# A new order at the start of a three-layer cross network: block 0's shifts first, first products and first weight sum earlier, fewer filler products

### What does this kernel compute?

```
# x0: (512, 39, 16); f0: (39*39, 128); f1, f2: (128*39, 128)
xk = x0
for W in (f0, f1, f2):
    z = einsum('bfd,bgd->bfgd', x0, xk).reshape(b, f * g, d)
    xk = einsum('bpd,pm->bmd', z, W)
    outs.append(xk)
return sum(concatenate(outs, axis=1), axis=-1)      # (512, 384)
```

### What does the change do?

The selecting matmuls of block 0 and then those of block 1 come in plain order, so the first five are t = -1 to 3 of block 0, and block 1's unshifted rows come ninth. The fillers at the start go from 50 to 40, and the 16 in the middle are gone. DVE makes the first two rests, then two products, then the other two rests. ACT converts the first three groups of w1 before block 1's `base`. POOL adds the first weight pair before the last selection tiles.

```diff
--- before.py
+++ after.py
@@ -59,13 +59,14 @@
 V_OPS = [sum(PIECES[i][1] for _, i in V_STEPS[:k]) for k in range(len(V_STEPS) + 1)]
 RING = 3
 W2_LOADS = [(i, min(i + 2, NG)) for i in range(0, NG, 2)]
-WARM, WARM_MID, WARM_LAST, WARM_COLS = 50, 16, 40, 128
-
-
-SHIFTED = [(0, -1), (0, 0), (0, 1), (1, -1)] + [(0, t) for t in range(2, PT)] + [(1, t) for t in range(PT)]
+WARM, WARM_LAST, WARM_COLS = 40, 40, 128
+
+
+SHIFTED = [(0, t) for t in range(-1, PT)] + [(1, t) for t in range(-1, PT)]
 SHIFT_AT = {item: u for u, item in enumerate(SHIFTED)}
 AHEAD = 5
 SEL_PARTS = [(-1, 0), (0, 1), (1, 4), (4, PT)]
+SYM_AFTER = [[], [], [0], [1, 2, 3]]
 X_PARTS = [(0, SEL + N // 2), (SEL + N // 2, SEL + N)]
 X1L_AT = {(1, 1): 1}
 Y1_AT = {(2, 1): 1}
@@ -336,7 +337,6 @@
             keep_warm(vbank[0], WARM)
             for item in SHIFTED[:AHEAD]:
                 shift(*item)
-            keep_warm(Sbank, WARM_MID)
             todo = SHIFTED[AHEAD:]
             for k in range(NB):
                 for t in range(PT):
@@ -422,8 +422,10 @@
             act.wait_ge(x_loaded[1], 16)
             head_x(2)
             head_x(3)
+            for i in range(3):
+                head_w1(i)
             copy_base(1)
-            for i in range(8):
+            for i in range(3, 8):
                 head_w1(i)
             head_x1(0)
             head_w1(8)
@@ -515,11 +517,15 @@
 
             dve.memset(xhl[F // 32 * 32:REST_ROW, :].bitcast(F32), 0.0).then_inc(gap_ready, 1)
             dve.memset(sel[F // 32 * 32:REST_ROW, :, :].bitcast(F32), 0.0).then_inc(gap_ready, 1)
-            for part in range(HEADS):
-                if part % 2 == 0:
-                    dve.wait_ge(x_loaded[part // 2], 16)
-                rest_x(part)
-            for t in range(PT):
+            dve.wait_ge(x_loaded[0], 16)
+            rest_x(0)
+            rest_x(1)
+            products(0, 0)
+            products(0, 1)
+            dve.wait_ge(x_loaded[1], 16)
+            rest_x(2)
+            rest_x(3)
+            for t in range(2, PT):
                 products(0, t)
             for t in range(4):
                 products(1, t)
@@ -588,12 +594,15 @@
             for part, (t0, t1) in enumerate(SEL_PARTS):
                 if part:
                     pool.wait_ge(sel_ready, 2 * part)
+                if part > 1 and SYM_AFTER[part - 1]:
+                    pool.wait_ge(w0sym_ready, 1)
                 pool.tensor_copy(sel_out(0, t0, t1), sel_in(t0, t1)).then_inc(sel_ready, 1)
                 pool.wait_ge(sel_ready, 2 * part + 1)
                 pool.tensor_copy(sel_out(REST_ROW, t0, t1), sel_in(t0, t1)).then_inc(sel_ready, 1)
-            pool.wait_ge(sel_ready, 2 * len(SEL_PARTS))
-            for part in range(len(W0_PARTS)):
-                symmetrise(part)
+                if part:
+                    pool.wait_ge(sel_ready, 2 * part + 2)
+                    for k in SYM_AFTER[part]:
+                        symmetrise(k)
             for i in range(NG):
                 rest_w1(i)
             for j in range(TILES):
```

### What does the profiler show before the change?

How to read it: one execution, slowest core, us unless ns; L and a number is a source line. 1 busy time by engine, 2 the same in 40 slices (tenths; PEclk the granted TensorE clock), 3 DMA queues, 4 the chain that set the end, 5 groups by cost and what they waited for, 6 DMA issues and landing times.

```text
span 96.8 us, 1765 instructions; the slowest of 8 cores (93.4 to 96.8 us)
## 1 busy us (share of the span) xinstructions
PE 89.8 (93%) x564; PEld 69.3 (72%) x564; DVE 67.6 (70%) x216; ACT 50.7 (52%) x159; POOL 64.4 (67%) x74
## 2 busy tenths in 40 slices
PE   5991999999999999999999999999999999999770
PEld 5971745544478888888888888888879888879450
DVE  5327625568518999799798699699692659999112
ACT  4422686060068658658658658658654465950210
POOL 1289799997003888968968968968868084698100
PEclk9999589999999999999999999999999999999999
DMA  2999999999950000000000000000000000000000
GB/s 37 197 229 265 294 322 333 316 312 350 323 195 6 0 3 0 0 3 14 7 0 3 0 0 0 0 0 0 3 0 7 0 0 7 0 3 7 0 14 7
DMA packets 3521, 7.88 MB, mean 81 GB/s; under 512 B 682, under 2 KB 1130, under 8 KB 3384
## 3 DMA queue, kind: packets, MB, share of 16 engines
q1 hardware_dynamic: 3460, 7.69, 26.9%
q10 hardware_dynamic: 52, 0.08, 0.3%
HBM read 7.67 MB, written 0.10 MB: 80 GB/s over the span
## 4 chain that ended last, share of the span: by engine, by line
PE 80%; POOL 6%; DVE 6%; ACT 3%; issue 2%; POOLq 1%; DVEq 0%; ACTq 0%
PE vbank L293 8%; PE vbank L295 8%; PE vbank L294 7%; PE l1bank L263 7%; PE sbank L291 7%; PE sbank L290 7%; PE sbank L289 7%; PE Sbank L263 6%; PE vbank L317 6%; PE l1bank L331 5%; POOL prod L564 4%; DVE acc L503 3%; PE Sbank L311 2%; PE sbank L254 2%; PE vbank L254 2%
## 5 line engine op out<-in xcount | busy, mean ns | idle before, releaser
L503 DVE SCALAR_TENSOR_TENSOR acc<-vbank,xcol,acc 128x128 f32<-128x128 f32 x168 | 46.0, 344 | 8.0 <-PE vbank L295 7.8
L408 ACT ACTIVATE prod<-sbank,xcol 128x128 f32<-128x128 f32 x128 | 36.3, 370 | 19.1 <-PE sbank L291 18.8
L564 POOL TENSOR_TENSOR prod<-prod,prod 128x512 f32<-128x512 f32 x24 | 31.0, 1291 | 12.8 <-ACT prod L408 10.0
L293 PE MATMUL vbank<-w1h,x1l 128*128 128x512 f32 (+1 forms) x37 | 15.8, 427 | 0.0
L295 PE MATMUL vbank<-w1l,x1h 128*128 128x512 f32 (+1 forms) x37 | 14.1, 381 | 0.0
L294 PE MATMUL vbank<-w1h,x1h 128*128 128x512 f32 (+1 forms) x37 | 14.1, 380 | 0.0
L554 POOL TENSOR_TENSOR w1l<-w1raw,w1h 128x512 fp32r<-128x512 f32 (+1 forms) x10 | 12.2, 1252 | 0.8 <-ACT w1h L364 0.8
L289 PE MATMUL sbank<-w1h,x1h 128*128 128x512 f32 x29 | 11.7, 404 | 0.0
L291 PE MATMUL sbank<-w1h,x1l 128*128 128x512 f32 x29 | 11.4, 393 | 0.0
L290 PE MATMUL sbank<-w1l,x1h 128*128 128x512 f32 x29 | 11.4, 392 | 0.0
L577 POOL TENSOR_TENSOR prod<-prod,acc 128x256 f32<-128x256 f32 x7 | 5.2, 740 | 6.2 <-DVE acc L503 6.2
(11 more groups left out here) (65 smaller groups left out, 120.2 us busy)
## 6 DMA issues: line engine op xcount, KB each, us to landing
w1raw<-w SPq DMA_DIRECT2D x9, 256.0 KB, 8.2
w2raw<-w SPq DMA_DIRECT2D x4, 512.0 KB, 14.5
xd<-xdiag SPq DMA_DIRECT2D x1, 1280.0 KB, 12.4
w0pair<-w SPq DMA_DIRECT2D x3, 256.0 KB, 5.4
w2raw<-w SPq DMA_DIRECT2D x1, 448.0 KB, 16.5
w1raw<-w SPq DMA_DIRECT2D x1, 192.0 KB, 8.6
xcol<-xcols SPq DMA_DIRECT2D x1, 156.0 KB, 9.3
w0pair<-w SPq DMA_DIRECT2D x1, 128.0 KB, 3.0
```

The source lines that it names most:

```text
L293: pe.matmul(out, l, wh, start=True, stop=False)
L408: op = act.activation(out[:, e * M:(e + 1) * M], sbank[k % RING][:, e * M:(e + 1) * M], ACT.Copy, scale=xcol[:, j * F + f + e:j * F + f + ...
L503: op = dve.scalar_tensor_tensor(a, src, x, a, ALU.mult, ALU.add)
L564: pool.tensor_tensor(p[:, :], o[:, :], p[:, :], ALU.add).then_inc(adds_done[j], 1)
```

### How long did it take before?

| what | value |
|---|---|
| median of 3 runs | 98.88 us |
| the profiled execution's own time | 98.58 us |
| its span on the slowest core (core 2) | 96.8 us |
| spans of cores 0 and 6 (granted clock 0.982, as core 2) | 96.5 and 95.8 us |
| spans of cores 1, 3, 4, 5, 7 (granted clock 0.995 to 1.000) | 93.4 to 93.9 us |
| busy: PE, DVE, POOL, ACT | 93%, 70%, 67%, 52% |
| share of PE in the chain that ended last | 80% |
| POOL copies of a selection tile for t = 1 to 3 or 4 to 6 | 0.48 us each, two to a step |
| ACT copy to `base` | 0.60 us |

### What happened to the run time?

Faster: a run takes 4.5% less time than it did.

The changed kernel takes 94.36 us (median of 4 executions, 94.17 to 94.52) against 98.79 us for the kernel before beside it (98.69 to 98.95). The ratio is 0.9549, 95% interval 0.9521 to 0.9577: 4.5% faster. The profiled execution took 94.21 us, with spans of 92.1 to 92.4 us. Executions in which the cores of one die ran longer at a lower clock, or which took over 1.5% more than the fastest of their kernel, are left out of the ratios.

A forecast was written before the change was run, and what follows sets the result against it. TensorE was taken as the bound, its stream fixed from the third layer-1 product, which starts at 10.2 us instead of 14.72. Slowest span 92.4 plus 1.8 us between span and time gives 94.2 us, range 93.6 to 96.4.

The forecast's parts named there:

- the stream of TensorE from the third layer-1 product on: Layer-1 products and scores on TensorE: run almost without a break; third product to start at 10.2 us, against 14.72 and 11.83.
- base was ready: Start of the kernel, core like core 2: base (0.60 us) done at 6.5 us, after the first shift at 5.8.
- two products of DVE: Start of the kernel, DVE: two products of 0.69 us each, done at 7.9 us.
- the rests at 9.33: Start of the kernel, DVE after its two products: two rests of 0.79 us each, done at 9.5 us.
- POOL's first weight sum: Start of the kernel, POOL: first weight sum ends near 7.1 us, where it had begun at 7.73.
- The gains of 4.4 and 1.6 us: Third layer-1 product: forecast 4.5 us sooner on the slowest core, 1.6 us on a core with no fall.
- a slowest span of 92.4: Whole kernel if no core's clock falls: slowest span about 92.4 us, plus 1.8 us between span and time.
- ten fillers off the start: TensorE's start: removing 10 of 50 fillers, which took 5.44 us, saves 1.1 us.
- DVE's first product being held behind the second half: DVE at the start: its first product (9.36 us) is no longer held behind the second half; no separate size given.
- The slack of block 1's first product: Block 1's base waits for three ACT conversions, but its first product has about 0.7 us slack, so nothing is lost.
- The cost of a fall: If one core still has half clock for 3 us: costs about 1.5 us, giving 95.7 us.
- The slower side that it named: Layer-1 stage: clock falls there with gaps of 0.3 to 0.7 us, block 1's base late: 99.5 us; slower 0.06.

### Why was the prediction right?

**The cause.** The gain comes from TensorE's order: block 1's unshifted rows stood fourth among the shifts, and TensorE, which takes its matmuls in order, stood empty until DVE had made the rests of the second half, the low parts of the rows that this shift reads (2.20 us on the slowest core). With that one order put back into the changed kernel it took 98.88 us, 1.0012 times the kernel before (0.9988 to 1.0036): the whole gain is gone. With the same old order but 40 filler products in the empty stretch it took 96.21 us (0.9760). So in the changed kernel the order's 4.6% is 2.5% of clock, which fell to 0.50 of full speed in or after the empty stretch (a fall, from here on), and 2.1% of waiting. The order by itself, put into the kernel before, took 96.70 us (0.9799): 2.0%. The two figures differ since the parts work together: with the old order put back into the changed kernel the half clock lasted 6.8 us on five of eight cores, against 3.4 us on the fallen cores of the kernel before. On top of the order the ten fillers at the start give 1.2%, and 1.3% is left for DVE's order and the rest together, which no run takes apart.

**The bound and the sum.** The prediction took the stream of TensorE from the third layer-1 product on as fixed and asked only when it starts. It put that at 10.2 us against 14.72 on the slowest core and 11.83 on a core without a fall; measured were 10.29 and 10.20. The steps before it came near too, on core 2: base was ready at 6.67 us (6.5 predicted), two products of DVE at 7.99 (7.9), the rests at 9.33 (9.5), and POOL's first weight sum at 7.04 (7.1). The gains of 4.4 and 1.6 us appear at the end of the spans: 96.8 became 92.4, 93.9 became 92.3. With no core's clock fallen it expected a slowest span of 92.4 and 94.2 us; measured were 92.4 and 94.36. The later stages neither gave back nor added anything that shows.

**Why the slowest core gained 4.4 and others 1.6.** The time is that of the slowest core, and before the change some core fell in every execution on record. Core 2's lag of 2.89 us behind core 1 at the third product splits into 1.26 us up to the fourth shift (9.38 against 8.12), where the first shift came 0.8 us later and the second pair of rests took 1.58 us instead of 1.08, and 1.63 us from there on, nearly all at half clock. So only the second part is the fall. Both had to go to level the cores: with 50 fillers in the changed kernel no core fell, and the spans were still 92.1 to 93.6 us.

**The fillers.** The prediction took 1.1 us for ten fillers off the start. With 50 fillers in it the changed kernel took 95.47 us instead of 94.36: 1.1 us. But it holds only for cores where the fillers run slowly up to their end: in the changed kernel core 2 begins its first shift at 5.25 us, where it was 6.25, while core 1 goes from 5.45 to 5.15, where DVE's rests hold it. And it is not the cause: 40 fillers alone in the kernel before took 97.71 us (0.9896), with six of eight cores still at half clock for some time.

**What it got only roughly.** It spoke of DVE's first product being held behind the second half, and told of TensorE's idle time only as a wait for the rests; it did not say which part of the change decides. The new shift order alone took 96.70 us, with no fall but a wait of 1.75 us for exactly that product of DVE, so the product's place seems to matter second. The slack of block 1's first product was put at 0.7 us and is 1.0 us or more: it ends at 14.44 us on core 1 and at 14.73 on core 2, and its layer-1 product starts at 15.66 and 15.76. The cost of a fall was put at 1.5 us, for 3 us at half clock. A fall lasts 3.4 us in the traces, half of which is 1.7; with the weight sums late again an execution with one fallen core took 95.79 us and one with none 94.38. But where the old shift order was put back the half clock lasted twice as long on most cores and cost 2.5 us. The slower side that it named, a fall in the layer-1 stage with only short gaps left, did not occur in the four executions. The edge may be near, though: with the first weight sum late, TensorE idles 0.73 us there, and in three of five executions some cores had a mean clock of 0.978 or 0.979.

The Trainium skill, TensorE: Matmul & The Clock Gate, Part 1, says of the clock: "the default state is throttled, and activity releases the throttle", and that the moment at which the speed changes differs from run to run. The paces in the traces agree with the first: 40 fillers at the start of the changed kernel took 4.45 us on core 2 (0.11 us each), 40 between the shifts of the kernel with the filled stretch 2.41 us (0.06 each). For the second they show a spread between the cores of one execution: in the kernel before the first shift behind 50 fillers came anywhere between 5.04 and 6.26 us. The Trainium skill's section on HAM oscillation, on the same page, describes a kernel whose clock falls again in each wait for data; the kernel with the old shift order put back shows one such fall, with DVE's rests in the place of the data, while with the new shift order alone waits of up to 1.93 us passed without one.

### What carries over to other kernels?

On an engine that works in order, look at what each early instruction waits for, not at how useful its result will be: one matmul for the second block, put fourth, held the whole of layer 1 behind it. On TensorE price such a gap twice, as a wait and as a risk of half clock on the work behind it, and test the second by filling the gap with products that nobody reads. When the metric is the slowest of eight cores, compare the cores of one execution first: between the slowest core and one without a fall it was 2.9 us here, of a gain of 4.4, and 1.6 of the 2.9 came from the half clock.

### What did the hardware show that was not expected?

- A short empty stretch is no safe one, and its length does not decide. With 40 fillers alone, core 1 fell after an empty stretch from 6.64 to 8.09 us, core 2, empty from 7.04 to 8.34, did not. Core 3 was empty from 5.91 to 6.42 and from 6.91 to 7.85 us, and by the windows its clock fell at about 7.3, inside the second stretch, and stayed at 0.50 until about 14.1. Core 7 of the kernel before has the same two stretches, to 0.01 us, and no fall. With the new shift order alone, an empty stretch from 8.66 to 10.59 us brought no fall either. The windows from 7 to 8 us of core 3 with 40 fillers alone and of core 7 before:

```profile
7.00:8.00 1.00, 0.15 (x1) 0.15 (x2) 0.97 (x3) 0.00 (x0) 0.91 (x2) 0.63 0.86 285
```

```profile
7.00:8.00 1.00, 0.15 (x1) 0.15 (x2) 0.97 (x3) 0.00 (x0) 0.91 (x2) 1.00 0.92 240
```

- Which cores fall changes from one execution of a kernel to the next: in those on record of the kernel before it was one to seven of the eight.
- A fall lasts 3.4 us or twice that in these traces: the mean clock of a core's span is then near 0.98 or near 0.963 (core 1 and core 3 with 40 fillers alone: 0.982 and 0.961, with spans of 95.6 and 96.6 us).
- At the start the fillers run at 0.11 us each while the granted clock reads 1.00, and later at 0.06 at the same reading: in the first microseconds the pace of equal products tells more than the clock column.
- Forty products that compute nothing took 2.7 us off a kernel of 98.88 us (2.5% by the ratios).
